# Cross-attention and mixture of experts on one core: spills on another queue, split pieces spread out, seven gathered-row buffers

### Which function is being tuned?

```python
# x (4,1024,1024), ctx (4,1024,512), float32
def xattn(logits, features, Wq, bq, Wk, bk):
    query = einsum('bnc,dc->bnd', features, Wq) + bq
    key   = einsum('bnc,dc->bnd', features, Wk) + bk
    attention = softmax(einsum('bnd,bmd->bnm', query, key), axis=-1)
    return einsum('bln,bmn->blm', logits, attention)

def ffn(x, gate_w, w1, w2, w3, sw1, sw2, sw3, expert_bias):   # 8 experts, top 2, hidden 704
    xt = x.reshape(4096, 1024)
    scores = sigmoid(xt @ gate_w.T)
    _, sel = top_k(scores + expert_bias, 2)
    ...                       # rows sorted by expert, scaled by their score
    routed_out = grouped_swiglu(routed_in, w1, w2, w3, num_tokens_per_expert)   # bfloat16
    shared = silu(xt @ sw1.T) * (xt @ sw3.T) @ sw2.T
    return shared.at[tok_idx].add(routed_out)

x = x + xattn(layernorm(x), ctx, ...)
x = x + ffn(layernorm(x), ...)
```

### What does the change do?

Spills of projected units are issued by GpSimd instead of SyncE. The early pieces (end of attention) and the late pieces (feed-forward) are issued and split between other work instead of three at once, or six and then three; late pieces are two per item in four items, with two more in the first three items of block 0. Dispatch buffers go from one pair to two, and the last block normalizes and dispatches two tiles in each of its items 1 and 2. Expert weights are loaded behind all dispatches, those of expert 1 behind the first gathered rows. Gathered-row buffers go from four to seven. The shared down weights are loaded in the routed stage.

```diff
+GR = 7
+GD = GR - 1
...
-        self.dsp = [hid(f"dsp{p}", [P, D], BF16) for p in (0, 1)]
+        self.dsp = [hid(f"dsp{p}", [P, D], BF16) for p in (0, 1)] + \
+                   [at(f"dsp{p}", [P, D], BF16, w + 24576 + 2048 * p) for p in (2, 3)]
...
-        self.g = [rt(f"g{p}", [P, D], BF16) for p in range(4)]
+        self.g = [rt(f"g{p}", [P, D], BF16) for p in range(5)] + \
+                 [at(f"g{p}", [P, D], BF16, a1 + 53248 + 2048 * (p - 5)) for p in (5, 6)]
...
+        late = []
+        late_in = {}
+        for b in range(NB - 1):
+            for p in range(4):
+                first = len(late)
+                if b == 0 and p < 3:
+                    late += [(-1 - (8 + p), 0), (-1 - (8 + p), 1)]
+                late += [(b + 1, 2 * p), (b + 1, 2 * p + 1)]
+                late_in[b, p] = range(first, len(late))
...
 # SyncE: context loads of the prologue
-                for u in (2 * g - 2, 2 * g - 1):
-                    if u in spill_at:
-                        spill(u)
...
 # SyncE: attention
                 if t + 2 < NT:
                     load_xt(t + 2)
+                if t >= 24:
+                    load_early(3 * (t - 24))
                 if t >= 2:
                     store_x2t(t - 2)
+                if t >= 24:
+                    load_early(3 * (t - 24) + 1)
                 if t >= 1:
                     store_x1(t - 1)
+                if t >= 24:
+                    load_early(3 * (t - 24) + 2)
...
-                if t >= 24:
-                    for n in range(3 * (t - 24), 3 * (t - 23)):
-                        load_early(n)
...
 # SyncE: shared blocks
-            for n in range(6):
+            for n in late_in[0, 0]:
                 load_late(n)
...
-                    if p < JT:
+                    if (b, p) in late_in and (b, p) != (0, 0):
+                        for k in late_in[b, p]:
+                            load_late(k)
+                    if b == 0 and p in (0, 1, 4, 5):
+                        load_xo(p if p < 2 else p - 2)
+                    if 0 < b < NB - 1 and p < JT:
                         load_xo(JT * b + p)
+                    if b == NB - 1 and p < 2:
+                        load_xo(JT * b + 2 * p)
+                        load_xo(JT * b + 2 * p + 1)
+                    if n == NB * ITEMS - 2:
+                        first_rows()
...
+            def load_g(t):
+                if t >= GR:
+                    eng.wait_ge(s.p_gt, t - GR + 1)
+                row = eng.value_load(m.table[0:1, 0, t:t + 1], min_val=0, max_val=GROWS - P)
+                eng.dma_start(m.g[t % GR][:], rows_d[bass.ds(row, P), :]).then_inc(s.d_g[t % GR], 16)
+
+            def first_rows():
+                eng.wait_ge(s.v_plan, PLAN)
+                for k in range(2 * TOPK):
+                    eng.wait_ge(s.d_dsp[k], 16 * NT // 2)
+                eng.wait_ge(s.d_tail, 16 * E)
+                eng.wait_ge(s.d_idle, 16 * IDLE)
+                for t in range(GD - 1):
+                    load_g(t)
...
+            eng.wait_ge(s.p_up, ITEMS * NB)
+            load_g(GD - 1)
             for t in range(ET):
-                if t + 3 < ET:
-                    load_g(t + 3)
+                if t + GD < ET:
+                    load_g(t + GD)
                 if t >= 1:
                     store_y(t - 1)
+                if t == 3:
+                    for c in range(HC):
+                        eng.dma_start(m.wd_raw[:, c], sw2[c]).then_inc(s.d_wd, 16)
...
 # GpSimd
+            for u in spilled:
+                n = spill_at[u]
+                eng.wait_ge(s.v_ul, u + 1)
+                eng.dma_start(qk_d[u], m.res[n % 2][:].bitcast(F32)).then_inc(s.d_spill[n % 2], 16)
...
-                if t >= NT - 3:
-                    early_expert(t - NT + 3)
+            eng.wait_ge(s.p_up, ITEMS * (NB - 1) + 2)
+            load_up(0)
+            eng.wait_ge(s.p_up, ITEMS * (NB - 1) + 3)
+            load_down(0)
             eng.wait_ge(s.p_up, ITEMS * (NB - 1) + 5)
+            for t in range(GD - 1):
+                eng.wait_ge(s.d_g[t], 16)
+            load_up(1)
             load_down(1)
...
 # ScalarE: attention
-                if t >= 1:
-                    x2t_copy(t - 1)
                 if t >= 24:
                     for n in range(3 * (t - 24), 3 * (t - 23)):
                         early_high(n)
+                if t >= 1:
+                    x2t_copy(t - 1)
...
 # VectorE: attention
+                if t >= 24:
+                    early_low(3 * (t - 24))
                 if t >= 1:
                     normal(t - 1)
+                if t >= 24:
+                    early_low(3 * (t - 24) + 1)
                 if t + 1 < NT:
                     x_low(t + 1)
                 if u < NT:
                     att_low(u)
+                if t >= 24:
+                    early_low(3 * (t - 24) + 2)
...
 # VectorE: shared blocks
+                        if b < NB - 1 and 1 <= p <= JT:
+                            row_normal(JT * b + p - 1)
+                        if b == NB - 1 and 1 <= p <= 2:
+                            row_normal(JT * b + 2 * p - 2)
+                            row_normal(JT * b + 2 * p - 1)
                         if b == NB - 1 and p == 1:
                             plan()
-                        if 1 <= p <= JT:
-                            row_normal(JT * b + p - 1)
```

More of the change, by code:

```diff
@@ L93, in __init__ @@
             one(n) for n in ("v_rt", "v_routed", "p_rk", "v_de", "v_dest"))
-        self.d_xo, self.v_xo, self.a_dsp, self.d_dsp = ring("d_xo", 2), one("v_xo"), one("a_dsp"), ring("d_dsp", 2)
+        self.d_xo, self.v_xo, self.a_dsp, self.d_dsp = ring("d_xo", 2), one("v_xo"), one("a_dsp"), ring("d_dsp", 2 * TOPK)
         self.p_cnt, self.v_plan, self.d_tail, self.v_slot = one("p_cnt"), one("v_plan"), one("d_tail"), one("v_slot")
         self.d_wup, self.d_wdn, self.g_w = ring("d_wup", 2), ring("d_wdn", 2), one("g_w")
-        self.d_g = ring("d_g", 4)
+        self.d_g = ring("d_g", GR)
         self.p_gt, self.a_gt, self.p_ru, self.a_sil, self.v_rh = (
@@ L317, in early_piece @@
             return xt_piece(0, h) if k < 0 else wu_piece(k, h)
+        late = []
[7 more added lines that the diff above has]
+                late_in[b, p] = range(first, len(late))
         def late_piece(n):
-            return wu_piece(8 + n // 2, n % 2) if n < 6 else xt_piece((n - 6) // DC + 1, (n - 6) % DC)
+            k, h = late[n]
+            return wu_piece(-1 - k, h) if k < 0 else xt_piece(k, h)
         def stored(n):
@@ L337, in sync_program @@
             eng.dma_start(m.eb[:], ebias.broadcast_to([P, E])).then_inc(s.d_gate, 16)
[L339 to L342, removed]
             def load_xt(t):
@@ L386, in sync_program @@
                         load_x(t)
-            spill(NU - 2)
             for u in range(8, 12):
                 load_q(u)
-            spill(NU - 1)
             def store_x1(t):
@@ L439, in load_late @@
                     eng.wait_ge(s.v_s2, n - 2)
-                if n >= 6 and (n - 6) % DC == 0:
-                    b = (n - 6) // DC + 1
+                if late[n][0] > 0 and late[n][1] == 0:
+                    b = late[n][0]
                     for t in range(JT * b, JT * b + JT):
                         eng.wait_ge(s.d_x2t[t % 2], nth(t, 2))
-                eng.dma_start(m.st2[n % 3][:].rearrange("p (c n) -> p c n", n=P) if n < 6
+                eng.dma_start(m.st2[n % 3][:].rearrange("p (c n) -> p c n", n=P) if late[n][0] < 0
                               else m.st2[n % 3][:], late_piece(n)[0]).then_inc(s.d_s2[n % 3], 16)
@@ L471, in sync_program @@
                     n = b * ITEMS + p
[L472 to L476, removed]
-                    if p < JT:
-                        load_xo(JT * b + p)
+                    if (b, p) in late_in and (b, p) != (0, 0):
[4 more added lines that the diff above has]
+                    if 0 < b < NB - 1 and p < JT:
+                        load_xo(JT * b + p)
+                    if b == NB - 1 and p < 2:
[3 more added lines that the diff above has]
+                        first_rows()
                     store_h(n)
@@ L486, in sync_program @@
                                 eng.dma_start(rows_d[bass.ds(row, P), :], m.zeros[:]).then_inc(s.d_tail, 16)
[L487 to L496, removed]
             def store_y(t):
@@ L604, in load_down @@
                 eng.dma_start(m.we_d[:, e % 2], w2[e]).then_inc(s.d_wdn[e % 2], 16)
[L606 to L613, removed]
             for t in range(NT):
@@ L627, in gpsimd_program @@
                         rows_d, bass.IndirectOffsetOnAxis(ap=m.dest[b % 2][:, k, j:j + 1], axis=0),
-                        m.dsp[k][:], None).then_inc(s.d_dsp[k], 16)
-                if t >= NT - 3:
-                    early_expert(t - NT + 3)
+                        m.dsp[t % 2 * TOPK + k][:], None).then_inc(s.d_dsp[t % 2 * TOPK + k], 16)
+            eng.wait_ge(s.p_up, ITEMS * (NB - 1) + 2)
+            load_up(0)
```

(56 more changed lines are left out.)

### Where does the old version spend its time?

How to read it: one execution, slowest core, us unless ns; L and a number is a source line. 1 busy time by engine, 2 the same in 40 slices (tenths; PEclk the granted TensorE clock), 3 DMA queues, 4 the chain that set the end, 5 groups by cost and what they waited for, 6 DMA issues and landing times.

```text
span 2021.8 us, 29176 instructions
## 1 busy us (share of the span) xinstructions
PE 1886.4 (93%) x9959; PEld 1416.5 (70%) x9959; DVE 774.6 (38%) x1346; ACT 610.1 (30%) x813; POOL 189.1 (9%) x300
## 2 busy tenths in 40 slices
PE   7699999998899999999996699999999869999999
PEld 6578888887677778777874366565665546588887
DVE  5555666655531323222221123232222213256665
ACT  5544444433332423232322123232232213210110
POOL 0001111110101101111102000000000000032221
PEclk9799999999999999999998799999999989999999
DMA  5355544445442343333429512535236492177774
GB/s 190 134 168 192 190 160 156 153 155 186 162 141 99 129 137 131 115 119 115 141 84 270 125 64 64 141 100 179 84 83 150 116 202 78 53 244 261 250 260 156
DMA packets 130885, 300.04 MB, mean 148 GB/s; under 512 B 12224, under 2 KB 51264, under 8 KB 126656
## 3 DMA queue, kind: packets, MB, share of 16 engines
q1 hardware_dynamic: 117056, 228.96, 33.8%
q0 software_dynamic: 13696, 69.22, 13.5%
HBM read 226.30 MB, written 107.48 MB: 165 GB/s over the span
## 4 chain that ended last, share of the span: by engine, by line
PE 79%; DMA 12%; issue 3%; DVE 3%; ACT 2%; SPq 1%; POOL 1%; POOLq 0%; ACTq 0%; DVEq 0%
PE ps_a L1414 10%; PE ps_b L1414 9%; PE ps_b L1507 8%; PE ps_c L1493 8%; PE ps_a L1493 7%; PE ps_a L1360 7%; PE ps_b L1360 7%; PE ps_a L1546 6%; PE ps_c L1546 6%; DMA rt_g<-rows_d 5%; PE ps_d L1334 3%; DMA rows_d<-hid_dsp,hid_dest 2%; PE ps_c L1328 2%; DMA we<-in_w 2%; PE ps_d L1481 1%
## 5 line engine op out<-in xcount | busy, mean ns | idle before, releaser
L1493 PE MATMUL ps_c<-we,rt_gt 128*128 x1136 | 269.9, 320 | 11.4 <-POOLq L648 10.4
L1414 PE MATMUL ps_a<-xt,wu 128*128 128x512 f32 x1152 | 267.5, 391 | 7.1 <-DVE hid_hs L1044 7.1
L1493 PE MATMUL ps_a<-we,rt_gt 128*128 x1136 | 268.7, 319 | 0.0
L1414 PEld LDWEIGHTS ps_a<-xt,wu 128*128 128x128 f32 x1152 | 217.6, 189 | 54.3 <-DVE hid_hs L1044 6.2
L1414 PE MATMUL ps_b<-xt,wu 128*128 128x512 f32 x960 | 226.5, 395 | 0.0
L1225 DVE TENSOR_TENSOR rt_rh<-rl_sil,ps_a 128x352 bf16<-128x352 f32 x142 | 67.6, 517 | 406.5 <-ACT rl_sil L855 406.5
L1414 PEld LDWEIGHTS ps_b<-xt,wu 128*128 128x128 f32 x960 | 181.2, 190 | 37.6
L1507 PE MATMUL ps_b<-we,rt_ht 128*128 x852 | 195.9, 380 | 2.1 <-DVE rt_ht L1217 1.2
L1493 PEld LDWEIGHTS ps_c<-we,rt_gt 128*128 128x128 bf16 x1136 | 110.5, 100 | 68.1 <-issue 13.3
L1493 PEld LDWEIGHTS ps_a<-we,rt_gt 128*128 128x128 bf16 x1136 | 113.4, 100 | 62.0
L1507 PEld LDWEIGHTS ps_b<-we,rt_ht 128*128 128x128 bf16 x852 | 83.0, 97 | 99.2 <-issue 18.7
(11 more groups left out here) (188 smaller groups left out, 2554.3 us busy)
## 6 DMA issues: line engine op xcount, KB each, us to landing
we<-in_w POOLq DMA_DIRECT2D x16, 1408.0 KB, 14.6
rt_g<-rows_d SPq DMA_DIRECT2D x71, 256.0 KB, 2.9
y_d<-rl_y SPq DMA_DIRECT2D x71, 256.0 KB, 2.0
rows_xraw<-in_xt SPq DMA_DIRECT2D x32, 512.0 KB, 4.4
rows_xr<-in_x SPq DMA_DIRECT2D x32, 512.0 KB, 3.3
x_d<-rows_xr SPq DMA_DIRECT2D x32, 512.0 KB, 3.5
xt_d<-rows_x2t SPq DMA_DIRECT2D x32, 512.0 KB, 3.6
hid_xo<-x_d SPq DMA_DIRECT2D x32, 512.0 KB, 4.9
```

The lines of the kernel that those rows point to most:

```text
L1414: ins = eng.matmul(bank[:, i], m.wu[k][:, hw, c, :], xb[:, hx, c, :], start=first and c == 0, stop=last and c == DC - 1)
L1493: ins = eng.matmul((m.pc, m.pa)[i // 2][:, i % 2, 0:HALF], m.gt[t % 2][:, c, :], m.we_u[:, buf, c, i * HALF:(i + 1) * HALF], start=c == 0, ...
```

### What were the times without the change?

| what | before |
|---|---|
| time, median of 3 runs (range) | 2021.31 us (2018.23 to 2021.34) |
| the profiled execution's own time | 2023.58 us |
| its span | 2021.8 us |
| TensorE matmuls busy | 1886.4 us, 93% |
| VectorE, ScalarE, GpSimd busy | 774.6, 610.1, 189.1 us |
| granted TensorE clock, mean | 0.967 |
| moved on the hardware queue, on the GpSimd queue | 228.96 MB, 69.22 MB |

### What was expected?

With TensorE busy 93% of the span, the change could win only where TensorE idles. The terms 28 + 26 + 15 + 16 + 9 - 4 gave 90 us, for a forecast of 1931 us, range 1893 to 1978.

### Faster or slower?

The edit saved 4.9% of the run time.

The changed kernel takes 1920.95 us (1919.19 to 1921.77) against 2019.77 us for the kernel before beside it: a ratio of 0.9511, 95% interval 0.9494 to 0.9527. The profiled execution has a span of 1920.0 us, 101.8 us less than before.

What follows compares the result with a forecast made beforehand.

Steps and rivals of the forecast that it cites:

- five places: Where TensorE idles: routed stage 28 us, its start 26, prologue 15, end of attention 16, first feed-forward block 9.
- Routed stage: Six tiles ahead should cover gathers of 18.40 us beside an expert's weights; four places give 28 us.
- 4 us for the output weights: Routed stage: 4 us taken off the gain because shared output weights are now loaded ahead of result stores.
- The price per place: Routed stage: 7.0 us lost per place, from 233 matmuls in 40 us against 776 in 110 us.
- the one place left out of the sum: Routed stage: a fifth wait for gathered rows, expected to turn probably into a wait for weights, so not counted.
- The count of tiles: Routed stage: three tiles ahead did not cover a gather of 18.40 us; six of about 8 us should.
- Start of the routed stage: Last four dispatches leave in two pairs ahead of planning, weights behind them: 26 us of a 31.0 us wait and clock.
- Prologue: Context transfers of 9.06 and 7.05 us, issued behind spills, start earlier on their own queue: 15 us.
- End of attention: TensorE waits 14.2 us for normalized rows because split pieces hold ScalarE and VectorE in one lump; with clock, 16 us.
- First shared blocks: First feed-forward block: 7.1 us of TensorE waits for the product, 9 us with the clock.
- The other side that the prediction feared: Late pieces in seven blocks and result stores crowded by weights return all gains as stalls: 2030 us; slower given 0.04.

### Why was the prediction right in the sum, and where a step was off?

The time fell from 2019.77 to 1920.95 us because TensorE, the same 9959 matmuls in hand, sat idle 74.7 us less and ran them 27.1 us faster at a clock that was lowered for less time. No single part does it: the prologue gave 17.6 us, the end of attention 21.6 us, the first shared blocks 12.0 us, the start of the routed stage 24.4 us and the routed stage itself 26.2 us. The prediction put 94 us on the same five places and took 4 us off; the traces show 101.8 us.

- **Routed stage, 28 us predicted, less 4 us for the output weights; 26.2 us measured.** The reason holds: with the gathered-row buffers put back from seven to four the stage went from 612.2 to 637.6 us and the kernel to 1946.39 us. The price per place, idle time plus slow clock taken from the matmuls that a disturbed stretch lacks, was close. So was the one place left out of the sum: there a gather's wait of 5.0 us and a weights' wait of 10.4 us became one weights' wait of 18.6 us. The count of tiles was wrong: three tiles of 8 us would have covered a gather of 18.40 us. They did not, because a gather is issued behind an earlier tile's result store and with four buffers it had 15.0 us until TensorE wanted its rows. One tile more is enough: with five buffers the kernel took 1919.12 us, which cannot be told from seven.
- **The 4 us for the output weights were not there.** These loads now go out from 1092.77 us on, and from 1085 to 1135 us TensorE waited for nothing; result stores held ScalarE for 4.3 us and VectorE for 3.0 us, off the path.
- **Start of the routed stage, 26 us predicted, 24.4 us measured.** The prediction named two parts: the last four dispatches leave in pairs ahead of the planning, and the weights start behind them. With one tile at a time behind the planning again the gap to the first matmul on expert weights was 30.9 us, and with the weights between the dispatches again 33.1 us, against 15.6 us with the whole change and 40.0 us before: each part is needed, and they need each other. In the kernel before, the chain ran through those four dispatches, one waiting for the other to land (7.59, 5.47, 13.01 and 5.29 us), and the first gather behind them; with the weights early in the changed kernel it was a store of zero rows of 33.43 us that held the first gather, which the prediction had not seen. Three other parts were left in both runs, so their share is not shown: the second pair of dispatch buffers, the output weights' move out of the last block and the earlier issue of the first gathers.
- **Prologue, 15 us predicted, 17.6 us measured.** The reason holds: with the spills alone back between the context loads the first attention product started at 102.8 us instead of 86.9 us, and the kernel took 1935.02 us.
- **End of attention, 16 us predicted, 21.6 us measured: this step had the wrong reason for most of it and too small a clock.** The prediction blamed the lump of split pieces on ScalarE and VectorE. With that lump put back alone, the loads staying where the change puts them in SyncE's queue, only 6.7 us came back (100.8 us for the last eight row tiles, against 94.1 and 115.7 us). The other 14.9 us are the loads' place in SyncE's queue: they stood behind a row load that waits for the normalized rows, and the next normalization waited for the pieces. The idle 14.2 us were read rightly from the waits, but the clock added 7.3 us, not the 1.8 us that were put on it. That 16 us came as near as it did is partly luck: the gain came mostly from the loads' new place, which the prediction did not name.
- **First shared blocks, 9 us predicted, 12.0 us measured.** Of it 9.2 us are idle time (the 7.1 us of waits for the product and one of 2.1 us for the routing, which the sum left out), and 2.8 us are the clock. No run undid this part alone; that the waits are gone is read from the trace, and why is open. Two parts of the change bear on it, the pieces' new places and the second pair of dispatch buffers. In the kernel before, the longest of these waits (5.8 us, to 662.14 us) ended a chain over VectorE and ScalarE that began with a dispatch of 4.71 us, which speaks for the buffers.
- **The other side that the prediction feared, with pieces late for the next block's gate and result stores crowded by weights, did not come.** Pieces split as late as the fourth item did not hold the next block's gate: the stretch of shared blocks is 326.0 us in both traces, with TensorE busy throughout. Result stores did not take over the gathers' waits either; the longest took 16.0 us to land, and TensorE waited for none.

### What carries over to other kernels?

A queue takes its transfers in program order, so a transfer whose wait ends late holds all that stand behind it: here ten spills between the context loads cost 14.1 us. Look in the chain of waits for a transfer that was issued late only because another stood in front of it and waited, and move one of the two. For the depth of a buffer ring, take a transfer's time beside the heaviest traffic and compare it with the time that the transfer really has from its issue to its use: here some 19 us against 15 us with three tiles ahead. Each tile more adds one turn, some 8 us, so four were enough, and two more brought nothing that could be seen. When a wait of TensorE is priced, add the slow matmuls behind it: here 27.1 us beside 74.7 us of idle time.

### What did the runs show of the hardware?

Transfers of one size took very different times here, by what was under way beside them: a 256 KB store of zero rows took 33.43 us beside expert weights, and at most 4.8 us in the changed kernel, issued ahead of them; a gather of 256 KB had a median of 2.9 us and took 19.00 us beside the other first gathers and the weights that left 4 us ahead of it. The Trainium skill, DMA: Bandwidth & Descriptors, section Queues, rings and completion order, says that each DMA engine takes turns between the queues that have work for it, by packets; the stretched times agree with transfers that share engines, and no run here shows the size of a turn.

A matmul on 512 columns is seen at two speeds. In the attention stage of the kernel before, and then of the changed one, the durations in ns are least, median and most:

```profile
L1360 PE MATMUL ps_a<-att,rows_xh x512: 389/389/776, 104.5 to 541.3; 128*128 128x512 f32 x171
```

```profile
L1386 PE MATMUL ps_a<-att,rows_xh x512: 389/389/478, 86.9 to 503.1; 128*128 128x512 f32 x171
```

Before, the slowest take twice the time of the others. There the granted clock was 0.94 over the last eight row tiles, with 14.3 us of idle time between the matmuls; after, with no idle time there, it is 1.00, and no matmul of this kind takes more than 478 ns. The Trainium skill, TensorE: Matmul & The Clock Gate, section Part 1: The HAM clock gate, says that the array's clock is throttled unless activity releases it, 1.2 or 2.4 GHz; the trace agrees, 776 ns being twice 388.
